# A graph attention layer on one core: the first 56 gathered tiles come from x itself, and the values are projected inside the edge loop

**Profiler page.** One profiled execution on the slowest core, in us unless ns is written; L12 is line 12 of the kernel. 1 busy time (PEld: TensorE's weight loads), 2 busy tenths in 40 slices (PEclk: granted clock), 3 DMA queues, 4 the chain that ended last, 5 costly groups with the idle time before them and its releaser, 6 DMA issues.

```text
span 2329.3 us, 38645 instructions
## 1 busy us (share of the span) xinstructions
PE 1781.5 (76%) x11152; PEld 1091.5 (47%) x11152; DVE 1825.3 (78%) x3191; ACT 918.3 (39%) x1929; POOL 1693.6 (73%) x1771
## 2 busy tenths in 40 slices
PE   5568888777877778777877778777877778777577
PEld 4534544444444445444444444444444444444255
DVE  7659999777878788777877778777877888877656
ACT  8224444433434344334333434433343434434212
POOL 0677777777777777777777777777777777777575
PEclk9879999998889898999899999998898988989766
DMA  6798888777777777777777777777777777776345
GB/s 233 229 284 257 260 265 250 229 222 230 234 228 226 230 221 216 218 229 232 229 233 223 215 231 225 228 222 229 229 229 229 228 229 214 220 223 190 133 148 172
DMA packets 380467, 522.42 MB, mean 224 GB/s; under 512 B 68963, under 2 KB 288625, under 8 KB 366946
## 3 DMA queue, kind: packets, MB, share of 16 engines
q1 hardware_dynamic: 288273, 228.18, 32.5%
q10 hardware_dynamic: 35664, 179.21, 21.9%
q0 software_dynamic: 56320, 112.56, 17.7%
HBM read 435.16 MB, written 84.54 MB: 223 GB/s over the span
## 4 chain that ended last, share of the span: by engine, by line
POOL 57%; issue 20%; PE 8%; DVE 7%; DMA 5%; ACT 2%; ACTq 0%; POOLq 0%; SPq 0%; DVEq 0%
POOL qsrc L171 53%; DMA qsrc<-q_tab,idx_sb 4%; POOL st L180 3%; PE qd_ps L866 2%; PE k_ps L855 2%; DVE prod L1108 2%; ACT hb L356 1%; DVE onehot L1094 1%; DVE prod L1104 1%; PE qs_ps L875 1%; PE lg_ps L844 1%; DMA v_tab<-qs 1%; PE qv_ps L404 1%; DMA window<-q_tab 1%; DVE max_ps L1119 0%
## 5 line engine op out<-in xcount | busy, mean ns | idle before, releaser
L171 POOL DMA_INDIRECT qsrc<-q_tab,idx_sb x1661 | 1590.6, 958 | 514.0 <-issue 500.6
L866 PE MATMUL qd_ps<-onehot,window 128*128 128x128 f32 x3328 | 523.0, 308 | 144.8 <-DVE onehot L1094 138.4
L987 ACT COPY kq<-qd_ps 128x512 f32<-128x512 f32 x416 | 243.1, 584 | 876.3 <-PE qd_ps L866 875.5
L866 PEld LDWEIGHTS qd_ps<-onehot,window 128*128 128x128 f32 x3328 | 470.8, 218 | 219.3 <-issue 210.6
L1108 DVE TENSOR_TENSOR prod<-qs_ps,kq 128x1024 f32<-128x1024 f32 x416 | 506.3, 1217 | 15.7 <-PE qs_ps L875 14.5
L875 PE MATMUL qs_ps<-ident,qsrc 128*128 128x128 f32 x1664 | 278.5, 294 | 290.2 <-DMA qsrc<-q_tab,idx_sb 288.7
L855 PE MATMUL k_ps<-ea_sb,wk_sb 128*128 128x512 f32 x832 | 484.7, 668 | 12.5 <-DMA ea_sb<-in_ea 12.5
L1104 DVE SCALAR_TENSOR_TENSOR prod<-k_ps,bk_col,kq 128x512 f32<-128x512 f32 x416 | 310.1, 745 | 87.3 <-PE lg_ps L844 74.5
L875 PEld LDWEIGHTS qs_ps<-ident,qsrc 128*128 128x128 f32 x1664 | 201.4, 150 | 374.0 <-issue 364.5
L844 PE MATMUL lg_ps<-prod,heads 128*32 128x384 f32 x3328 | 365.7, 512 | 0.1
L981 ACT ACTIVATE kq<-k_ps,bk_col 128x512 f32<-128x512 f32 x416 | 285.9, 687 | 199.2 <-PE k_ps L855 198.2
(11 more groups left out here) (193 smaller groups left out, 1179.4 us busy)
## 6 DMA issues: line engine op xcount, KB each, us to landing
ea_sb<-in_ea ACTq DMA_DIRECT2D x104, 1024.0 KB
window<-q_tab SPq DMA_DIRECT2D x1664, 64.0 KB
state<-rows ACTq DMA_DIRECT2D x104, 576.0 KB
near_sb<-near_tab SPq DMA_DIRECT2D x104, 512.0 KB
pa_sb<-pa_tab SPq DMA_DIRECT2D x104, 258.0 KB, 8.0
qsrc<-q_tab,idx_sb POOLq DMA_INDIRECT x1661
xs<-in_x SPq DMA_DIRECT2D x15, 448.0 KB, 5.8
q_tab<-qs SPq DMA_DIRECT2D x14, 448.0 KB, 2.5
```

Of the source, the lines that this page charges most:

```text
L171: pool.indirect_dma_start(out=qsrc[0:n, r, j, :], out_offset=None, in_=q_tab, in_offset=bass.IndirectOffsetOnAxis(ap=idx_sb[0:n, u // QUAD ...
L866: t = nc.tensor.matmul(qd_ps[:, at], window[:, r, j, :], onehot[:, m % 2, at], start=True, stop=True)
L987: nc.scalar.copy(kq[:, m % 2, 1, :], qd_ps[:, :]).then_inc(qd_copied, 1)
```

**Starting point.**

| | us |
|---|---|
| median of three executions | 2326.72 (2324.99 to 2330.36) |
| profiled execution | 2331.17 |
| its span, first to last instruction | 2329.3 |

**Reference program.**

```python
h = jnp.maximum(_layernorm(x), 0.0)              # per node
q = (h @ Wq.T + bq).reshape(N, 8, 16)            # queries, 8 heads
k = (edge_attr @ Wk.T + bk).reshape(E, 8, 16)    # keys, per edge
v = (h @ Wv.T + bv).reshape(N, 8, 16)            # values
in_m, out_m, diag_m = sum(q[src]*k), sum(q[dst]*k), sum(q[src]*q[dst])   # over the 16
score = (softmax(in_m/4) + softmax(out_m/4) + softmax(diag_m/4)) * weight**lam
hsum = segment_sum(score[..., None] * v[dst], dst)     # softmax and sum per destination
out = x + leaky_relu(hsum @ Wo.T + bo, 0.1)
```

**Modification.**

- POOL gathers the first 14 groups (`XG`, 56 tiles) from `x` and not from `q_tab`. For these it waits only for the index table, whose load is now the first of SP's stream. Ahead of the 57th gather it waits for the query table (`queries_done`).
- Gathered rows of x have still to be normalised and projected. In the node pass DVE takes mean and variance of the 56 tiles (`source_stats`), ACT the root, DVE the scales (`source_scales`). In the loop ACT normalises a group's four tiles (`norm_sources`, up to two groups ahead), PE turns them, ACT copies the turned group out of `qs_ps` (`take_sources`), and PE multiplies the query weights with it into the same `qs_ps` (`project_sources`). The query bias is added by DVE in the product (a scalar_tensor_tensor in the place of L1108). In these groups the turn stands before the sums of the heads, the projection at the end of the group.
- Values leave the node pass. Units 4 to 101 take one node tile each: ACT loads it from x (`load_node`), normalises it with the scales of the node pass, PE turns it and projects it (bias by a product with a row of ones), ACT copies both out of the free quarter of `t_ps`, and stores the value tile (`store_node`).
- The ring has 20 groups and the features have 2 buffers instead of 3.
- POOL has no elementwise work: its memsets, the penalties (L424) and the weighing (L426) are on DVE. Nine of ACT's first 13 DMA issues are on SP, behind the x loads, which are 6 instead of 8.
- The loop's start is split: PE, SP and ACT's feature loads wait for the queries and some for the tables, DVE and ACT's eviction for everything.
- Some semaphores are merged; the output pass is otherwise as it was, and waits for the last value store.

```diff
-QRING = 4 * NG
-EAHEAD = 3
+QRING = 5 * NG
+EAHEAD = 2
+XG = 14
+XAHEAD = 2
+VFIRST = NG
...
         @block.sync
+            sp.dma_start(idx_sb[:, :, :].rearrange("p k n -> p (k n)"), idx[:, 0:IDXQ * QUAD * SUP]
+                         ).then_inc(idx_first, 16)
             for k, n in loads[0:2]:
                 load(k, n)
...
-            for k in range(NSTEP, 2 * NSTEP):
-                sp.wait_ge(qv_copied, k + 1)
-                store(k, v_v)
...
+            def source_stats():
+                for n in range(XG):
+                    dve.wait_ge(q_in[n], 16 * GRP)
+                    for j in range(GRP):
+                        s = nc.vector.bn_stats(xst[:, n, j, :], qsrc[:, n, j, :])
+                    s.then_inc(xst_step, 1)
+                dve.wait_ge(xst_step, XG)
+                for n, j in itertools.product(range(XG), range(GRP)):
+                    a = nc.vector.bn_aggr(xmv[:, n, j, :], xst[:, n, j, :])
+                a.then_inc(xst_step, 1)
...
-            take_qv(NSTEP)
             mark_nodes()
-            take_qv(NSTEP + 1)
-            dve.wait_ge(power_ready, 1)
+            mark_codes()
+            dve.wait_ge(power_ready, 2)
             nc.vector.tensor_tensor(att, by_chunk(power[:, :]), by_chunk(keep[:, :]), ALU.mult).then_inc(pa_ready, 1)
-            for k in range(NSTEP + 2, 2 * NSTEP):
-                take_qv(k)
-                if k == NSTEP + 4:
-                    mark_codes()
-                if k == NSTEP + 7:
-                    first_nodes()
-                    ends_of_rows()
+            source_stats()
+            first_nodes()
+            ends_of_rows()
+            source_scales()
...
         @block.gpsimd
                 for g in range(NG):
-                    need(pool, qs_turned, NG * u + g - QRING + 1)
+                    n = NG * u + g
+                    if n == XG:
+                        env["queries_done"](pool)
+                    need(pool, qs_turned, n - QRING + 1)
                     pool.sem_inc(pool_turns, 1)
-                    fetch_sources(pool, u, g)
+                    fetch_sources(pool, u, g, x if n < XG else q_tab)
...
         @block.tensor
+            def project_sources(n):
+                pe.wait_ge(xT_copied, n + 1)
+                nc.tensor.matmul(qs_ps[:, n % 2, :], wqv_sb[:, 0:F], hxT[:, n % 2, :], start=True, stop=True
+                                 ).then_inc(qs_turned, 1)
+            def turn_node(t):
+                pe.wait_ge(vh_ready, t + 1)
+                nc.tensor.transpose(v_ps, vh[:, :], ident[:, :])
+            def project_node(t):
+                pe.wait_ge(vT_copied, t + 1)
+                nc.tensor.matmul(v_ps, one_row[:, :], bv_sb[:, :], start=True, stop=False)
+                nc.tensor.matmul(v_ps, vhT[:, :], wqv_sb[:, F:2 * F], start=False, stop=True)
...
         @block.scalar
+                    if n < XG:
+                        take_sources(n)
+                    if n + XAHEAD - 1 < XG:
+                        norm_sources(n + XAHEAD - 1)
+                    if g == 3 and node_tile(h, q + 1) is not None:
+                        norm_node(node_tile(h, q + 1))
+                    if g == 2 and t is not None:
+                        store_node(t)
+                    if g == 1 and node_tile(h, q + 1) is not None:
+                        load_node(node_tile(h, q + 1))
                     if g == 2 and QUAD * h + q + EAHEAD < NCOL:
                         load_features(QUAD * h + q + EAHEAD)
                     if g == 0 and v is not None:
                         seed(v)
+                    if g == 0 and t is not None:
+                        take_node(t)
+                    if g == 1 and t is not None:
+                        take_value(t)
```

More of the change, by code:

```diff
@@ L228, in node_pass @@
         keep = sb("keep", [P, T])
+        mine = keep[:, :]
         codes = sb("codes", [P, 2, NM + 1])
@@ L467, in compare_dst @@
                                         ).then_inc(same_ready, 1)
+                dve.wait_ge(same_ready, 2)
+                nc.vector.tensor_scalar(pen, by_chunk(same[:, G:TEXT]), -1.0, BIG, ALU.add, ALU.mult
+                                        ).then_inc(pen_ready, 1)
             def offset_dst():
@@ L903, in turn_sums @@
                 need(pe, rows_ready, 3 * v + k)
+                if t is not None and k == 0:
+                    turn_node(t)
+                if t is not None and k == 1:
+                    project_node(t)
                 for a in range(A):
@@ L987, in take_qd, with norm_sources, take_sources, load_node @@
                 nc.scalar.copy(kq[:, m % 2, 1, :], qd_ps[:, :]).then_inc(qd_copied, 1)
+            def norm_sources(n):
+                act.wait_ge(xn_ready, 1)
+                for j in range(GRP):
+                    h = nc.scalar.activation(qsrc[:, n, j, :], qsrc[:, n, j, :], ACT.Relu, bias=xn[:, n, j:j + 1],
+                                             scale=xr[:, n, j:j + 1])
+                h.then_inc(xh_ready, 1)
+            def take_sources(n):
+                act.wait_ge(xT_turned, n + 1)
+                need(act, qs_turned, n - 1)
+                nc.scalar.copy(hxT[:, n % 2, :], qs_ps[:, n % 2, :]).then_inc(xT_copied, 1)
+            def load_node(t):
+                need(act, vT_copied, t)
+                act.dma_start(vh[:, :], x_v[:, t * F:(t + 1) * F]).then_inc(vx_in, 16)
+            def norm_node(t):
+                act.wait_ge(vx_in, 16 * (t + 1))
+                nc.scalar.activation(vh[:, :], vh[:, :], ACT.Relu, bias=nmr[:, t:t + 1], scale=rstd[:, t:t + 1]
+                                     ).then_inc(vh_ready, 1)
+            def take_node(t):
+                act.wait_ge(sums_turned, 3 * (t + VFIRST - 2) + 1)
+                nc.scalar.copy(vhT[:, :], v_ps).then_inc(vT_copied, 1)
+            def take_value(t):
+                act.wait_ge(sums_turned, 3 * (t + VFIRST - 2) + 2)
+                need(act, v_out, 16 * t)
+                nc.scalar.copy(vo[:, :], v_ps).then_inc(v_taken, 1)
+            def store_node(t):
+                act.wait_ge(v_taken, t + 1)
+                act.dma_start(v_v[:, t * F:(t + 1) * F], vo[:, :]).then_inc(v_out, 16)
             def seed(v):
@@ L1054, in unit @@
                         take_rows(NCOL - 2, 0, 0)
-            env["nodes_done"](act)
+            env["queries_done"](act)
             for u in range(EAHEAD):
                 load_features(u)
+            for n in range(XAHEAD):
+                norm_sources(n)
+            take_sources(0)
+            env["nodes_done"](act)
             act.wait_ge(ones_ready, 3)
@@ L1515, in out_pass @@
         pool_turns = env["pool_turns"]
-        step = [sem(f"node_step{i}") for i in range(5)]
+        score_step = sem("score_step")
         hv_ready = sem("hv_ready")
```

271 lines of the change are left out of this document (159 added, 112 removed).

**After the run.** New time over old: 0.9708, so faster.

| | before | after |
|---|---|---|
| median, us | 2326.39 (2324.99 to 2330.36, 4 runs) | 2258.57 (2257.55 to 2261.68, 4 runs) |
| profiled execution, us | 2331.17 | 2261.68 |
| its span | 2329.3 | 2259.9 |

The ratio is 0.9708, with a 95% interval of 0.9691 to 0.9725: 67.8 us less. The forecast was 2262 us. The kernel before was timed again beside each group of experiments, with medians of 2325.0 to 2329.6 us.

A forecast was written before the change was run, and what follows sets the result against it. GpSimd's gather stream was taken as the bound from first gather to last. Starting its 57th gather 65 us sooner, other terms costing 0, gave 2331.2 - 65 = 2266, or 2262 us from the median; its own range was 2254 to 2273.

The forecast's parts named there:

- The bound: GpSimd's gathers: end set by their start, 1661 steps of about 1.26 us and a fixed tail.
- The start of the stream: First gather at 4.0 us, 57th at 81 instead of 146.2: 65 us gained, bounds 44 to 73.
- Stretches: Early gathers lengthened beside wide DVE operations in the node pass: 7 us, from 10.7 us at a share of 0.72.
- The wait for the table: Ahead of the 57th gather: query table ready at 68 to 76 us, hidden behind 81, cost 0.
- The query pass 5 us sooner: Node pass: nine DMA issues leaving ACT let the pass start about 5 us earlier, last query eviction about 65 us.
- the 8 us of slack: Ring's first reused slot: 81st gather due at 111.3 us, first group projected at 103, so no wait.
- the two covers that I named: Ring slack of 5 to 8 us: at the 81st gather, and at the 15th group (177 us against 182).
- the ring holds GpSimd: Rival: first sources at 120 us and 6 us a group make the 15th 22 us late; 2284 us, chance 0.13.
- The ring in the first 14 groups: Loop's first groups, with projection work: 5.3 us each, bounds 4.8 (PE alone) and 7.5; no wait for slots.
- The values in the loop: A node tile in each of 98 units, hidden in PE's and ACT's idle time: cost 0.
- The two-buffer features: Loop's feature loads, still issued five groups (21 us) ahead of use with two buffers: cost 0.
- the 4.4 us a group assumed: Consumer's pace in the loop, using up the gathers' lead until near group 126, at 660 us.

The follow-up runs named there:

- x0: Kernel after with no tile gathered early from x (XG = 0), all else kept: 2323.61 us, ratio 0.9993 to the kernel before.
- x4: Kernel after with 16 early gathers from x instead of 56 (XG = 4): 2304.69 us, ratio 0.9907 to the kernel before.
- ring16: Kernel after with a ring of 16 groups instead of 20: 2280.36 us, ratio 0.9799 to the kernel before.
- late10: Kernel after with five unused wide one-input DVE reductions ahead of the gathered tiles' scales, so the loop starts later: 2268.56 us, ratio 0.9755.
- b_early: Kernel before with the index load first on SP and the first 56 tiles gathered from x, neither normalised nor projected: 2316.04 us, ratio 0.9968.
- two_in: Kernel after plus an unused 1024-wide DVE tensor_tensor, both inputs in SBUF, in each of 88 units: six executions, 2284.0 to 2328.6 us.
- under4: Kernel after with the marks' two-input DVE operation replaced by four one-input tensor_scalar of 99 columns: ratio 0.9726, against 0.9708 for the kernel after.
- one_in: Kernel after plus an unused 1024-column DVE tensor_reduce, one input in SBUF, in each of the first 88 units: 2264.75 us, ratio 0.9730.
- ring16_ea3: Kernel after with a ring of 16 groups instead of 20 and three feature buffers instead of two: 2282.95 us, ratio 0.9790.

**Why the prediction was right.**

**The bound.** Right, and shown from both sides: x0, x4 and the full change put 0, 16 and 56 gathers ahead of the table and gain 1.4 (not told from none), 20.3 and 67.8 us, and the last two are 1.2 to 1.3 us a gather. Two stops of the stream (ring16, late10) come out as 22 and 10 us.

**The start of the stream.** The first gather was put at 4.0 us and came at 4.10; the 57th at 81 and came at 80.17. Stretches were put at 7 us: 80.17 - 4.10 - 70.0 is 6.1. That this term was near was luck in part. The six operations that it is made of, 10.7 us, took 9.7 and cost 4.3 us, a share of 0.45 and not 0.72; and L615, the L586 of before, which the prediction had beside a gather in its own rows and left out of the new sum, cost 1.6 more. In the other runs with 56 early gathers the 57th started at 77.6 to 79.8 us, by which of these met a gather's beginning. The wait for the table was hidden as said: ready at 73.5 us (x0) and 73.8 (x4), within 68 to 76, and nothing but the usual 0.3 us at the gather.

**The query pass 5 us sooner.** This step failed. ACT's queue was free, but DVE's statistics then waited for x, as the timeline of the kernel after shows:

```profile
8.97 1.45 DVE L450 BATCH_NORM_STATS2 stats<-xs 128x6 f32<-128x128 f32 x7 [1.51 <-DMA xs<-in_x]
...
11.35 2.80 ACT L369 ACTIVATE hb<-xs,nmr,rstd 128x128 f32<-128x128 f32 x7
...
14.35 1.45 DVE L450 BATCH_NORM_STATS2 stats<-xs 128x6 f32<-128x128 f32 x7 [3.04 <-DMA xs<-in_x]
```

The first normalisation began at 11.35 us instead of 12.67, and waits for x come to 7.2 us in four places. The third step's statistics began at 14.35 instead of 12.6, the first eviction ended at 27.1 instead of 24.2, and the tenth at 59.1 instead of 56.5; only behind it do the penalties come on DVE, so they are not the cause. The last eviction ended at 71.1 us, later than before (69.4), not at 65. ACT's long queue had been hiding that x would not be there much sooner. What delayed x is shown in part by where the first eviction ends: 25.4 us in b_early (the index load first, x in 8 loads), 25.8 in x0 (x in 6 loads, the other issues moved, no early gathers), 26.2 in x4, 26.3 to 28.3 in the eight runs with 56 early gathers, one traced execution each.

From there the 6 us go through: the statistics of gathered rows began at 79.0 and not at 73, the scales were done at 104.0 and not at 98. On the way DVE waited for the last early gathers, until 92.5 us and not 84, which shorter statistics and aggregations made up for:

```profile
92.51 0.87 DVE L462 BATCH_NORM_STATS2 xst<-qsrc 128x6 f32<-128x128 f32 x4 [3.39 <-DMA qsrc<-in_x,idx_sb]
```

First sources came at 110.6 instead of 103 (the other 1.6 us are in the first group), and the 8 us of slack, one of the two covers that I named, were 0.15. It decided nothing only because the stream itself needed the slot at 111.55 and not sooner. late10 shows what 10 us more would have done, and in two_in, under4 and one_in the stream did stop at this place, for 1.3, 1.9 and 2.6 us; the rival "the ring holds GpSimd" was nearer than its 0.13 says. That the forecast held to 3 us in spite of this step was luck.

**The ring in the first 14 groups.** Sizes: 4.7 us a group and not 5.3 (first to 14th projection 61.0 us for 13 groups), at the bound of PE alone. Since this is less than the 5.05 us of four gathers, nothing was lost after the first slot, as said.

**The values in the loop.** Free, as said: x0 has them too and takes no longer than the kernel before. The two-buffer features are free as well (ring16_ea3). PE first waited for a gathered tile at 548 us and not near 660: the loop took less in the stretch behind the first groups than the 4.4 us a group assumed. From 180 to 300 us it runs with DVE busy for 115.58 of 120 us and 30 groups, 4.0 us each:

```profile
180.00:300.00 120.00, 110.15 (x770) 65.27 (x772) 115.58 (x193) 64.96 (x149) 90.70 (x97) 1.00 0.90 275
```

The mean granted TensorE clock is 1.00 here and was 0.95 from 200 to 344 us before; PE's waits for DVE's one-hot masks ahead of the picks fell too, from 18.8 us at 34 groups to 9.8 at 30. I have not separated the two.

**The remaining 3.4 us.** The stream behind the 57th gather is 3.6 us shorter. From there on, 61 gathers took over 1.0 us before, 15.8 us more than 0.945 us each; in the kernel after it is 48 gathers and 13.3 us. That is 2.6 of the 3.6; the others have a mean of 945.8 ns against 946.3, which makes 0.8. That the first sum changes with the rhythm under4 shows; why it fell here is not settled.

**Stretched gathers.** The two rows of before agree in kind with what the first 56 show, but the share of 0.72 is not one to carry over, as said above. The gathers of the kernel after beside the other wide operations:

```profile
60.93 1.89 DVE L493 TENSOR_SCALAR pa<-runs 128x1664 f32<-128x1664 f32 x1
62.01 0.95 POOL L186 DMA_INDIRECT qsrc<-in_x,idx_sb  x1 [0.30 <-issue]
...
63.73 1.88 DVE L498 TENSOR_TENSOR near<-dst_i 128x1664 bf16<-128x1664 int32 x1
64.52 1.91 POOL L186 DMA_INDIRECT qsrc<-in_x,idx_sb  x1 [0.30 <-issue]
...
67.64 1.03 DVE L507 TENSOR_SCALAR dist_sb<-dist_sb 128x1664 f32<-128x1664 f32 x1
...
77.17 1.88 DVE L615 TENSOR_TENSOR pa<-dist_sb,keep 128x1664 f32<-128x1664 f32 x1
77.33 2.54 POOL L186 DMA_INDIRECT qsrc<-in_x,idx_sb  x1 [0.30 <-issue]
```

The four operations with two inputs in SBUF up to the 57th gather (L490, L498, L531, L615) all stretch the gather that begins during them. Of the one-input operations, L504 and L507, which do 1664 columns in 1.08 and 1.03 us one right behind the other, stretch a gather to 2.06 us (66.73), while L493, the penalties, takes 1.89 us for 1664 columns and leaves its gather at 0.95 (62.01). This is what the Trainium skill's rule says (SBUF — State Buffer, "Who interferes with whom"): a one-input operation contends with GpSimd only in a two-port mode. Which mode these ran in no view shows; the lengths alone suggest it. The tensor_reduce of one_in stretched none. Two_in adds what the two rows of before could not show: only a gather that begins during the operation is held.

**What to carry to other kernels.**

If one queue works without a gap from its first instruction to its last, ask only what its first instruction waits for and what could stop it later; here 56 gathers of 1.25 us moved in front of that wait are worth nearly 56 x 1.25 us, and the load of the engines with more busy time says little: 106 us more on DVE cost 6 (one_in). When a producer gains a lead, recompute every ring from the consumer's first release: a depth that was never a limit became one at once, and the consumer's start, which the ring had covered, then costs microsecond for microsecond. And look at what else stands in the producer's queue: 7 us of small work, itself waiting for another engine, held 56 independent gathers until 66 us.

**What the hardware showed unexpectedly.**

- A gather that begins during a DVE operation with two inputs in SBUF ends 0.81 to 0.85 us after that operation's end (82 of 88 in two_in), while one that is already running keeps its 0.95 us. Executions of the program with 88 such operations of 1.22 us lay between 2284 and 2329 us, those of the kernel without them within 4.2 us.
- The same tensor_tensor with one input in PSUM holds none of the 383 gathers that begin during it (L1251 in the kernel after).
- It seems to work the other way too. L477 took 2.99 us before, from 63.39, with POOL's 5.41 us elementwise operation beside it (60.08 to 65.49), and the same operation takes 1.08 us after (L504). It ended 0.89 us after POOL's.
- The early gathers read the same x that the node pass loads at that time, and were not stretched by it: no gather between 5.5 and 59 us took over 0.95 us.
